# Banded attention: the next sequence's second queries and keys are turned ahead of the second unit's product with the values

## The edit

`turn_qk(n + 1, 1)` moves from behind `attend(n, par, 1, ...)` to ahead of it, in TensorE's order alone. The numbers of the uses of the `TU` banks stay as they were, and no other engine's order changes. It happens once for each of the sequences 0 to 14 in each of the four calls.

```diff
                     turn_unit(n, 1, use(n, 2))
+                    if not last_one(n):
+                        turn_qk(n + 1, 1, use(n, 3))
                     attend(n, par, 1, use(n, 2))
                     if not last_one(n):
-                        turn_qk(n + 1, 1, use(n, 3))
                         values(n + 1, 1 - par)
```

## The program it belongs to

```python
def _layer(x, wqkv, qs, ksc, wo, ...):
    h = shift_token(x)
    q, k, v = jnp.split(h @ wqkv, 3, axis=-1)
    q, k, v = (to_heads(q), to_heads(k), to_heads(v))
    q = l2norm(q) * qs
    k = l2norm(k) * ksc
    q, k = rotary_xpos(q, k)
    # each window of 64 queries sees its own 64 keys and the 64 before it
    sim = jnp.einsum('bhwid,bhwjd->bhwij', bq, bk)
    mask = (i < j) | (i > j + WINDOW) | (j == -1)
    attn = jax.nn.softmax(jnp.where(mask, -jnp.finfo(sim.dtype).max, sim), axis=-1)
    out = jnp.einsum('bhwij,bhwjd->bhwid', attn, bv)
    x = x + out @ wo
    ...
```

## Where the time went without the edit

| | before |
|---|---|
| time, median of 3 runs | 4951.88 us (4947.64 to 4952.36) |
| the profiled execution's own time | 4944.98 us |
| its span in the profile | 4943.2 us |
| TensorE busy (matmul) | 3869.5 us, 78% |
| VectorE busy | 3500.3 us, 71% |
| ScalarE busy | 2940.0 us, 59% |
| GpSimd busy | 2314.4 us, 47% |
| 60 us inside banded attention (1900 to 1960 us) | PE 52.60, DVE 52.72, ACT 40.33, POOL 41.81 us busy; granted TensorE clock 1.00 |

### Profiler output for the unedited kernel

How to read it: one execution, slowest core, us unless ns; L and a number is a source line. 1 busy time by engine, 2 the same in 40 slices (tenths; PEclk the granted TensorE clock), 3 DMA queues, 4 the chain that set the end, 5 groups by cost and what they waited for, 6 DMA issues and landing times. The chain is left out here.

```text
span 4943.2 us, 97966 instructions
## 1 busy us (share of the span) xinstructions
PE 3869.5 (78%) x30580; PEld 2622.9 (53%) x30580; DVE 3500.3 (71%) x8519; ACT 2940.0 (59%) x6330; POOL 2314.4 (47%) x1559
## 2 busy tenths in 40 slices
PE   6888788887888868877876886887788745638898
PEld 5777555554777745535543553554455343534573
DVE  6999677776899968837873886886588452633673
ACT  6888688886788856635652775665366412412453
POOL 5999511110899946616641221663466052160230
PEclk8999999998899989988998998999899957869998
DMA  4000088886000000000001441000000033222000
GB/s 178 0 0 0 23 300 296 280 286 199 2 0 0 0 19 22 19 20 17 22 17 36 103 104 51 20 22 14 23 19 22 22 93 81 79 43 74 13 1 22
DMA packets 222594, 314.48 MB, mean 64 GB/s; under 512 B 33638, under 2 KB 136508, under 8 KB 219580
## 3 DMA queue, kind: packets, MB, share of 16 engines
q1 hardware_dynamic: 210108, 301.65, 19.8%
q0 software_dynamic: 12288, 10.49, 1.4%
HBM read 139.58 MB, written 147.33 MB: 58 GB/s over the span
## 5 line engine op out<-in xcount | busy, mean ns | idle before, releaser
L2323 POOL TENSOR_TENSOR l0b_S<-l0b_sim 128x1024 f32<-128x1024 f32 x256 | 479.7, 1913 | 130.8 <-ACT l0b_sim L2387 112.5
L2323 POOL TENSOR_TENSOR l0a_S<-l0a_sim 128x1024 f32<-128x1024 f32 x256 | 479.8, 1914 | 69.1 <-ACT l0a_sim L2387 56.0
L2356 PE MATMUL l0b_WT<-ident,l0b_w 128*128 128x128 f32 x2048 | 272.3, 290 | 70.5 <-DVE l0b_w L2462 64.1
L2356 PE MATMUL l0a_WT<-ident,l0a_w 128*128 128x128 f32 x2048 | 267.6, 286 | 71.0 <-DVE l0a_w L2462 63.6
L2405 ACT ACTIVATE l0b_SG<-l0b_S 128x1024 f32<-128x1024 f32 x256 | 263.4, 1029 | 92.9 <-DVE l0b_w L2462 80.6
L2405 ACT ACTIVATE l0a_SG<-l0a_S 128x1024 f32<-128x1024 f32 x256 | 263.4, 1029 | 88.9 <-DVE l0a_w L2462 79.0
L2462 DVE SCALAR_TENSOR_TENSOR l0b_w<-l0b_S,l0b_best,l0b_SG 128x1024 f32<-128x1024 f32 x256 | 308.5, 1275 | 10.2 <-issue 6.4
L2462 DVE SCALAR_TENSOR_TENSOR l0a_w<-l0a_S,l0a_best,l0a_SG 128x1024 f32<-128x1024 f32 x256 | 308.5, 1275 | 9.8 <-issue 5.8
L2356 PEld LDWEIGHTS l0b_WT<-ident,l0b_w 128*128 128x128 f32 x2048 | 244.3, 149 | 93.5 <-DVE l0b_w L2462 93.4
L2356 PEld LDWEIGHTS l0a_WT<-ident,l0a_w 128*128 128x128 f32 x2048 | 237.2, 147 | 96.4 <-DVE l0a_w L2462 95.9
L855 ACT ACTIVATE l0att_XS<-l0att_XP 128x768 f32<-128x768 f32 x256 | 224.6, 877 | 71.1 <-PE l0att_XP L696 66.9
(11 more groups left out here) (691 smaller groups left out, 11765.3 us busy)
## 6 DMA issues: line engine op xcount, KB each, us to landing
shifted_rows<-l0att_XS SPq DMA_DIRECT2D x256, 384.0 KB, 3.1
l0att_BD<-shifted_rows SPq DMA_DIRECT2D x256, 256.0 KB, 3.5
expert_sums<-nothing SPq DMA_DIRECT2D x32, 528.0 KB, 15.2
strip_rows<-l1att_part SPq DMA_DIRECT2D x256, 64.0 KB
l1att_strips<-strip_rows SPq DMA_DIRECT2D x32, 512.0 KB
l1a_att_VX<-l1a_att_V SPq DMA_DIRECT2D x32, 256.0 KB, 3.1
l1b_att_VX<-l1b_att_V SPq DMA_DIRECT2D x32, 256.0 KB, 3.1
l2ac_back<-expert_sums SPq DMA_DIRECT2D x32, 256.0 KB, 4.3
```

The source lines that it names most:

```text
L2323: pool.tensor_tensor(S[:, h, :].rearrange("p (a c) -> p a c", a=NK), a, c, ALU.add).then_inc(sm["summed"], 1)
L2356: o = pe.matmul(WT[:, n // 4, (n % 4) * P:(n % 4 + 1) * P], w[:, h % W_RING, n * P:(n + 1) * P], ident[:, :], start=h == 0 and n % 4 == 0, ...
```

## On the chip

The kernel now needs 2.0% more time.

| | before | after |
|---|---|---|
| median of 4 runs | 4949.76 us (4945.5 to 4952.36) | 5044.54 us (5036.06 to 5046.62) |
| ratio after to before | | 1.0197 (95% interval 1.0181 to 1.0212) |
| span of the profiled execution | 4943.2 us | 5044.9 us |
| mean granted TensorE clock, whole span | 0.919 | 0.907 |

The kernel became 1.97% slower: 94.8 us by the medians, 101.7 us by the two spans. The direction was forecast, the size was not: the forecast was 4994 us, 4974 to 5004.

The account below looks back on a forecast made before the run. The prediction took a loop through VectorE and GpSimd as the bound, TensorE close behind. Scores 0.7 us late in 60 sequences add 42 us: 4952 + 42 = 4994 us, range 4974 to 5004.

Parts of the forecast that it names:

- Who sets the pace: Where the change acts, a loop through VectorE and GpSimd sets the pace; TensorE's scores just in time, slack about 0.1 us.
- The turning gains almost nothing from going first, as its input ends late: On TensorE, the turning of queries and keys waits for GpSimd's scale, so starts 0.1 to 0.2 us earlier at most.
- The scores 0.7 us later in each sequence, not made up: TensorE's scores end some 0.7 us after VectorE is free for the row maxima; the period grows by that.
- Sum: 60 sequences (15 in each of four calls) times 0.7 us is 42 us: Whole kernel: the delay of the scores in every sequence adds 42 us to 4952, giving 4994 us.
- a turning that gains nothing: Case where TensorE's moved turning starts no earlier: 0.85 us per sequence, 51 us in all.
- The other side: Something else than scores holds VectorE; the turning's 0.16 us earlier start reaches the loop, 4942 us; faster by over 0.2%: 0.05.

## Review

### Why the prediction was wrong

The changed kernel took 5044.54 us against 4949.76 before, 1.97% slower. The main cause is TensorE's clock. With the values' product moved behind the turning (the transposing of the next queries and keys), TensorE mostly stands idle 2.3 to 2.4 us for GpSimd's scale, in place of some 1.4 us for the copies of the turned exponentials. In 36 of 56 periods (a period is one sequence, from one scale of the first queries and keys to the next) its granted clock then fell from 1.00 to 0.50 (2.4 to 1.2 GHz). Each of these 36 periods took over 20.8 us; each of the 20 without a fall took under 19.7. Filling that wait with turnings that nobody reads, with all else as changed, brought the time down to 4981.91 us. So about 58 to 63 us of the loss (94.8 less 36.8, and 5044.54 less 4981.91) are the clock's, and the other 37 us (4981.91 against 4945.16 beside it) are the product's place behind the turning. The split is an estimate, as the changed kernel and the filled one were not timed side by side.

- **Who sets the pace.** The prediction said that a loop through VectorE and GpSimd does, with TensorE's scores just in time, about 0.1 us early. That held, with a slack nearer to nothing: the row maxima began 0.07 us behind the end of the scores before the change (2008.09 and 2008.02), and 0.07 us behind it after, where VectorE plainly waited for them (2021.68 and 2021.61). That wait was 0.65 us in a sequence at full clock.
- **The turning gains almost nothing from going first, as its input ends late.** That held: GpSimd's scale ended 2016.04 and the turning began 2016.17. Making TensorE wait for that scale in the old order, product first, gave 5045.83 us, the same time as the change. It is TensorE's wait without work that counts, not the order behind it.
- **The scores 0.7 us later in each sequence, not made up.** The size was nearly right: with the wait filled the period was 19.48 us against 18.85, which is 0.63 us, and 60 times that is 38 us; 36.8 us were measured.
- **"Sum: 60 sequences (15 in each of four calls) times 0.7 us is 42 us".** Here it failed. The sum priced the longer wait only by the work that comes later because of it, and kept every duration of the rows of before, all taken at a granted clock of 1.00. What the longer idle stretch does to the clock was put at nothing without a reason. In 36 of 56 periods the turning took 1.25 to 1.97 us in place of 1.09, and the period was about 21 us in place of 19.5. The mean period was 20.53 us: 1.05 us over that of the filled kernel, 63 us in 60 sequences. The upper end of the range, 5004 us, had been set by a turning that gains nothing, so the clock had no place in the range either. The trace of the kernel before held a sign of it: its waits at this place were 1.68 us or less in 52 of 56 periods, all at 1.00, and of the four others, of 2.36 to 2.47 us, two were followed by a fall to 0.50 and a turning of 1.67 us.
- **The other side.** Something else than the scores holds VectorE, and the kernel gets faster: a time faster by over 0.2% was given 5%. It did not come.

That the clock alone can do this was shown by leaving three quarters of the values' product out of the changed kernel. Behind the turning there was then too little to make the scores late at full clock (the few such periods were 18.80 to 19.03 us), yet the kernel took 5050.22 us, with 51 of 56 periods over 20 us, the clock having fallen in each of the 51. The same cut kernel with the wait filled took 4948.33 us, the time of before (ratio 1.0008, 0.9994 to 1.0022).

The Trainium skill, page "TensorE: Matmul & The Clock Gate", section "What's actually happening", says that a monitor sets the array's clock by how busy TensorE has been lately, with two states, 1.2 and 2.4 GHz. The traces agree: 0.50 and 1.00 are the levels between which these stretches move, and the fall comes late in the idle stretch or in the work right behind it. The filled kernel, which idles mostly 1.3 to 1.6 us at that place, kept 1.00 in all 56 periods.

What stays open is why a particular sequence is hit and the next is not: waits of 2.34 and 2.38 us, one sequence apart, had opposite outcomes. In the filled kernel four waits of 2.38 to 2.47 us, one in each call, brought no fall. Nor do the runs show why the clock fell more often (51 of 56 periods in place of 36) when three quarters of the product were left out.

### What to carry to other kernels

An instruction that fills an unavoidable wait of TensorE is worth more than its own length: moved away, it comes later, and it may take the full clock from the work right behind it. When a reordering lengthens TensorE's idle stretch, look in the trace of before for stretches as long as the new one and for the clock behind them, and price the work behind the new stretch at both clocks. Two levels in a period that was nearly even before (19.5 and 21 us here, from 18.7 to 18.9 in 54 of 56 periods) are the sign to look at the granted clock by stretches of 2 us, since an average over 60 us still reads 0.94 to 0.97.

### What the runs showed of the hardware that was not expected

- Less work made the kernel no faster (5050.22 us against 5044.54). With the full product behind a wait of 2.3 to 2.4 us the clock fell in 36 of 56 periods; with a quarter of it, in 51 of 56. Filling the same wait with 1.06 us of turnings, in which nothing useful is computed, was worth 62.6 us and 101.9 us.
- In the rows read here, a tiny VectorE instruction that begins during GpSimd's addition of two tiles ends only with it; the forecast already counted on that. The clip of 128x16 elements took 2.16 us when it began 0.22 us behind GpSimd's start (2018.87 and 2018.65) and ended with it; begun at 2000.03, as the addition of 1997.68 to 2000.04 ended, it took 0.17 us. The Trainium skill, page "GPSIMD Engine Reference", section "Specifications", lists the SBUF interfaces as shared with VectorE, with contention for VectorE instructions in a 2-port mode or with two SBUF inputs. These rows agree that the two meet. The clip has one tile as its input, so it does not meet the second condition; no run here tells whether it met the first.
